# Two-layer graph network, 32 graphs on one core: X's float16 halves transposed by a DMA in place of TensorE

## The chip, the cores and the metric

One core of one Trainium2 chip runs the whole program. The time is the device time in microseconds. The kernel before takes 415.51 us, the median of three runs (415.18 to 415.59).

## The reference, cut to what matters

There are 32 independent graphs. Each has 256 nodes with 256 features (`x`) and a weighted adjacency `A` of 256 x 256, all float32.

```python
# layer 0
y = x @ w;  s = y @ a                       # s: one number per node
E = exp(leaky(tanh((s_i + s_j) / 8) * 8, 0.1)) * A
h = (E / rowsum(E) * rowsum(A)) @ x @ w
x1 = layernorm(x + h)
# layer 1
si, sj = (x1 @ Wv + bv) @ aw halves
E1 = exp(leaky(sj_j + si_i + ab, 0.2)) * A
T  = E1 / (rowsum(E1) + 1e-12)
H  = x1 @ W0 + b0 + (T @ x1) @ W1 + b1 + (T @ (T @ x1)) @ W2 + b2
out = layernorm(x1 + relu(H))
```

The kernel computes `H` by Horner's rule: `G = x1 @ W2`, `U = T @ G + x1 @ W1`, `T @ U + x1 @ W0 + b`. The score columns of `si` and `sj` are folded into two extra columns of the product with W2. For `x1 @ W` the layer's input is needed with features on the partitions (transposed); it is split into two float16 halves, high and low, and so are the weights, and three float16 products (high-high, high-low, low-high) give a product of nearly float32's precision.

## The kernel before, in words

A graph's 256 rows lie on 128 partitions, two rows each (T = 2); its 256 features are C = 2 blocks of 128. Each step of the algorithm is a small function with one graph as its argument, issued on one engine. Each function waits on counting semaphores for what it needs, and signals one when done. The order of the steps on each engine is written out by hand or by a search: a `straight` list for the first graphs, a `steady` list that a hardware loop runs over (3 turns of an eight-fold unrolled body, so 24 rounds), and a `straight` list for the last graphs. In a `steady` list `(step, back)` means: in round r this step is for graph r - back. Engines don't wait for rounds, only for semaphores, but each engine takes its own steps strictly in order.

The steps of one graph, in order of data:

- PE `embed` (y = x w and s; 8 matmuls, bank pY), DVE `s0_column`, ACT `keep_y`. SP `send_s0` writes the column s to DRAM and `spread_s0` reads it back along the free axis on all partitions. For the first four graphs TensorE spreads it instead (`diagonal_s0`, PE `spread_s0`).
- ACT `tanh`, DVE `leaky0`, ACT `exp_0`, POOL `times_adj0`, PE `attend0` (8 matmuls, pY). ACT `sum_adj` gives the adjacency's row sums.
- DVE `residual0` (reciprocal, product, two scalar_tensor_tensor), `stats0`, `moments0`; POOL `std0` (variance + eps, then a power of -1/2); DVE `norm0` (line 768).
- PE `turn` (line 328): four float32 transposes of X1 into bank pT; ACT `high` (line 521) rounds pT x 2048 to float16; DVE `low` (line 785) takes the remainder.
- PE `weights2` (bank pX), `weights1` (p1), `weights0` (p0): 12 float16 matmuls each (line 338). DVE `s1_columns`, ACT `keep_G`, `keep_V1`, DVE `keep_V0`.
- SP `send_s1`, `spread_s1`; ACT `z`, DVE `leaky1`, ACT `exp_1`, POOL `times_adj1`.
- PE `hop1` (8 matmuls, pX), DVE `add_V1`, PE `hop2` (8 matmuls, pU), DVE `residual1`, `relu_add`, `stats1`, `moments1`, POOL `std1`, DVE `shift`, ACT `finish` and `store`.

The steady orders around the change are quoted in the diff below. TensorE's eight steps in a round are weights1, embed, turn, hop1, attend0, weights2, hop2, weights0. The loads of the first four graphs are issued by SyncE; all later ones (`next_xT`, `next_x`, `next_adj`, `next_rows`, 256 KB each) stand in ScalarE's order.

Of the kernel before, what the change touches and what calls it, by code (L numbers as in the profile page):

```python
# [11 lines left out]
F16 = mybir.dt.float16  # L12
U32 = mybir.dt.uint32
ALU = mybir.AluOpType
# [3 lines left out]
P = 128  # L18
SLOTS = 4
RING = 8  # L20
FIRST = 6
# [6 lines left out]
def graph_layers_kernel(nc, x, xT, adj, adjT, w, a, Wv, bv, aw, ab, Wk, bk, out):  # L28
# [10 lines left out]
    with ExitStack() as ctx:  # L39
# [64 lines left out]
        rstd0 = sb("rstd0", [P, SLOTS, T])  # L104
        waiter0 = sb("waiter0", [P, SLOTS, 1])
        waiter1 = sb("waiter1", [P, SLOTS, 1])
        XT = sb("XT", [P, 2, 2, C, T, P], F16)
# [22 lines left out]
        pT = ps("pT", [P, C, T, P])  # L130


        s0_banks = (p0[:, 0, :], p1[:, 0, :], pU[:, 0, :], p0[:, 1, :])
        s1_banks = {0: pU[:, 0, :], 1: pU[:, 0, :], B - 3: pY[:, 0, 0:N], B - 2: pY[:, 0, 0:N], B - 1: pY[:, 0, 0:N]}
# [23 lines left out]
        high_ready, low_ready, turned = sem("high_ready"), sem("low_ready"), sem("turned")  # L158
# [8 lines left out]
        shift_ready = sem("shift_ready")  # L167
# [5 lines left out]
        class Graph:  # L173


            def __init__(self, q, u, back):
                turns, self.place = divmod(u - back, RING)
                self.q = q + turns
                self.slot, self.half = self.place % SLOTS, self.place % 2
                self.number = self.q * RING + self.place  # L180
# [74 lines left out]
        def _(sp):  # L255
            sp.dma_start(w_a[:, :, 0:D], w.rearrange("(p c) o -> p c o", c=C)).then_inc(ld_w, 16)

            def xT_first(g):
                load_xT(sp, g)

            def x_first(g):
                load_x(sp, g)

            def adj_first(g):
                load_adj(sp, g)

            def rows_first(g):
                load_rows(sp, g)

# [13 lines left out]
            def spread_s1(g):  # L283
# [3 lines left out]


            straight(((xT_first, 0), (xT_first, 1), (rows_first, 0), (adj_first, 0), (xT_first, 2), (x_first, 0),
                      (xT_first, 3), (rows_first, 1), (adj_first, 1), (x_first, 1), (rows_first, 2), (adj_first, 2),  # L290
                      (x_first, 2), (rows_first, 3), (adj_first, 3), (x_first, 3), (send_s0, 4), (spread_s0, 4),
                      (send_s0, 5), (send_s1, 2)))
            steady(sp, ((spread_s0, 1), (send_s0, 0), (spread_s1, 4), (send_s1, 3)))
            straight(((spread_s0, -3), (send_s0, -2), (spread_s1, -6), (spread_s0, -2), (send_s1, -5),
                      (spread_s1, -5), (send_s0, -1), (send_s1, -4), (spread_s0, -1), (spread_s1, -4)), B)

        @block.tensor
        def _(pe):
# [44 lines left out]
            def weights2(g, bank_sem=U_ready, ahead=-2):  # L343
                done(pe, low_ready, g)
                freed(pe, g, bank_sem, ahead)
                weigh(g, pX, 0, D + 2, weighed2)

            def weights1(g, bank_sem=V1_kept, ahead=-1):
                first(pe, low_ready, g)
# [3 lines left out]
            def weights0(g, bank_sem=V0_kept, ahead=-1):  # L353
                first(pe, low_ready, g)
# [3 lines left out]
            def hop1(g, bank_sem=G_kept, ahead=1):  # L358
# [37 lines left out]
            def turn_top():  # L396

                pe.wait_ge(top_ready, 1)
                nc.tensor.transpose(pT[0:K + 1, 0, 0, :], top[:, :], identity32[:, :]).then_inc(top_turned, 1)

            def spread_top():

                pe.wait_ge(top_scaled, 1)
                nc.tensor.matmul(pT[:, 0, 1, 0:K + 1], ones[0:K + 1, :], top_diagonal[:, :], start=True, stop=True)\
                    .then_inc(top_spread, 1)
# [10 lines left out]
            def stay_warm(products):  # L416

                for _ in range(products):
# [7 lines left out]
                      (spread_s0, 1, None), (embed, 3, y_kept, -2), (attend0, 0), (turn_top, None),  # L426
                      (spread_s0, 2, None), (spread_top, None), (embed, 4, h_ready, -4), (attend0, 1),
                      (spread_s0, 3, tanh0, -3), (need_scales, None), (turn, 0, None), (attend0, 2), (need_W10, None),
                      (weights1, 0, tanh0, 1), (need_W2, None), (weights2, 0, h_ready, 1), (weights0, 0, tanh0, 3),
                      (turn, 1), (spread_s1, 0, tanh0, 2), (embed, 5), (weights2, 1, G_kept, -1), (weights0, 1),  # L430
                      (turn, 2), (hop1, 0), (spread_s1, 1, z1, -1), (attend0, 3), (weights2, 2), (hop2, 0, z1, 1),
                      (weights0, 2)))
            steady(pe, ((weights1, 5), (embed, 0), (turn, 3), (hop1, 5), (attend0, 2), (weights2, 3), (hop2, 5),
                        (weights0, 3)))
            straight(((embed, -2), (weights1, -7), (turn, -5), (hop1, -7), (attend0, -4), (weights2, -5),
# [468 lines left out]
```

## Time and profile before

| | |
|---|---|
| median of three runs | 415.51 us |
| the profiled execution's own time | 415.27 us |
| its span, first to last instruction | 413.3 us |
| mean granted TensorE clock | 0.992 |
| busy, TensorE matmul | 386.0 us (93%) |
| busy, VectorE | 334.8 us (81%) |
| busy, ScalarE | 227.2 us (55%) |
| busy, GpSimd | 159.9 us (39%) |
| DMA | 51.70 MB, mean 125 GB/s |

How to read it: PE is TensorE's matmul, PEld its weight load, DVE is VectorE, ACT ScalarE, POOL GpSimd, SP SyncE; a q behind a name is that engine's sequencer, which issues DMAs. `L338` is line 338 of the kernel. Matmuls overlap, so a row's duration is longer than the distance from one start to the next; stages on TensorE are best measured from start to start. `x8` at a row's end counts the instructions merged in it, and `[0.23 <-DVE X L768]` says that the engine was idle for 0.23 us before it, until line 768 on VectorE was done. The granted clock 1.0 is 2.4 GHz.

### The profile page before, as it was taken

The numbers are of one execution on the slowest core, as the hardware profiler recorded it, in microseconds if no ns is written. First come the engines' busy times: TensorE is split into PE (matmuls) and PEld (weight loads), VectorE is DVE, ScalarE is ACT, GpSimd is POOL, SyncE is SP. The second block draws the span as 40 slices with busy tenths as digits, with TensorE's granted clock in tenths as the row PEclk, the third lists the DMA queues.
The fourth block names the chain that finished last, engine by engine and source line by source line (L and its number), as shares of the span: only waits on it lengthen the run. The fifth ranks groups of instructions, "written<-read, shape, count | busy, mean of one in ns | idle before, by whom it ended". The sixth has DMA issues, their size and how long they took to land.

```text
span 413.3 us, 7802 instructions
## 1 busy us (share of the span) xinstructions
PE 386.0 (93%) x2383; PEld 327.4 (79%) x2383; DVE 334.8 (81%) x1013; ACT 227.2 (55%) x517; POOL 159.9 (39%) x205
## 2 busy tenths in 40 slices
PE   8578999999999999999999999999999999999882
PEld 8467888888888888888888888888888888888771
DVE  0849888888888888888888888888888878968984
ACT  1545565556565655655565556565655565447334
POOL 0232244443334444433344434334444433523431
PEclk9989999999999999999999999999999999999998
DMA  6955356764567445573465554672558642101012
GB/s 212 387 201 117 71 86 145 146 130 153 147 100 112 143 140 152 130 149 126 95 125 147 142 148 131 152 112 95 143 137 137 149 143 26 40 14 39 17 62 102
DMA packets 40948, 51.70 MB, mean 125 GB/s; under 512 B 11616, under 2 KB 20192, under 8 KB 40928
## 3 DMA queue, kind: packets, MB, share of 16 engines
q10 hardware_dynamic: 22512, 39.72, 38.3%
q1 hardware_dynamic: 18416, 11.73, 11.9%
q8 instruction: 10, 0.16, 0.2%
q14 instruction: 10, 0.08, 0.1%
HBM read 42.99 MB, written 8.44 MB: 124 GB/s over the span
## 4 chain that ended last, share of the span: by engine, by line
PE 47%; DVE 22%; POOL 18%; ACT 5%; issue 4%; DMA 3%; ACTq 1%; POOLq 0%; DVEq 0%
PE pX L365 13%; PE pY L318 12%; DVE X L768 11%; PE pX L338 8%; POOL E L614 7%; POOL rstd L605 6%; PE pT L328 5%; PE pU L375 4%; DVE E L775 4%; POOL var L603 4%; ACT E L490 3%; DMA bk_all<-in_bk 3%; PE p L338 3%; DVE X L725 2%; PE pY L306 1%
## 5 line engine op out<-in xcount | busy, mean ns | idle before, releaser
L614 POOL TENSOR_TENSOR E<-E,adj_in 128x512 f32<-128x512 f32 x32 | 41.7, 1304 | 141.1 <-ACT E L490 141.1
L338 PE MATMUL p<-Wh,XT 128*128 128x256 f16 x512 | 90.4, 272 | 0.4 <-issue 0.4
L338 PE MATMUL p<-Wl,XT 128*128 128x256 f16 x256 | 69.5, 271 | 0.0
L318 PE MATMUL pY<-y,E 128*128 128x257 f32 x248 | 60.7, 388 | 4.8 <-POOL E L614 4.7
L365 PE MATMUL pX<-G,E 128*128 128x257 f32 x256 | 61.4, 382 | 2.4 <-DVE U L759 1.1
L375 PE MATMUL pU<-U,E 128*128 128x256 f32 x256 | 60.8, 380 | 0.1
L768 DVE TENSOR_SCALAR X<-X,mv,rstd 128x256 f32<-128x256 f32 x64 | 48.9, 803 | 14.8 <-POOL rstd L605 14.6
L318 PEld LDWEIGHTS pY<-y,E 128*128 128x128 f32 x248 | 49.2, 200 | 11.2 <-POOL E L614 5.3
L306 PE MATMUL pY<-w_a,xT_in 128*128 128x257 f32 x240 | 57.4, 381 | 0.2 <-DMA xT_in<-in_xT 0.2
L338 PEld LDWEIGHTS p<-Wh,XT 128*128 128x128 f16 x512 | 49.4, 96 | 7.5 <-issue 0.8
L605 POOL TENSOR_TENSOR rstd<-var,minus_half 128x2 f32<-128x2 f32 x64 | 53.1, 830 | 5.0
L365 PEld LDWEIGHTS pX<-G,E 128*128 128x128 f32 x256 | 47.8, 196 | 7.9 <-issue 2.2
L375 PEld LDWEIGHTS pU<-U,E 128*128 128x128 f32 x256 | 48.0, 196 | 4.5 <-DVE U L759 0.3
L618 POOL TENSOR_TENSOR E<-E,adj_in 128x512 f32<-128x512 f32 x32 | 41.3, 1290 | 22.9 <-ACT E L517 22.9
L306 PEld LDWEIGHTS pY<-w_a,xT_in 128*128 128x128 f32 x240 | 44.6, 196 | 4.5 <-issue 0.3
L521 ACT ACTIVATE XT<-pT 128x512 f16<-128x512 f32 x32 | 19.1, 596 | 52.1 <-PE pT L328 52.1
L338 PE MATMUL pX<-Wh,XT 128*128 128x258 f16 x256 | 47.4, 273 | 0.1
L603 POOL TENSOR_TENSOR var<-mv,eps 128x2 f32<-128x2 f32 x64 | 22.7, 355 | 63.2 <-DVE mv L747 62.8
L490 ACT ACTIVATE E<-E 128x512 f32<-128x512 f32 x32 | 20.2, 630 | 47.6 <-DVE E L775 47.6
L537 ACT ACTIVATE res<-H,shift,rstd 128x256 f32<-128x256 f32 x64 | 34.8, 592 | 16.8 <-DVE shift L821 16.3
L517 ACT ACTIVATE E<-E 128x512 f32<-128x512 f32 x32 | 20.2, 630 | 34.2 <-DVE E L780 34.1
L338 PE MATMUL pX<-Wl,XT 128*128 128x258 f16 x128 | 34.9, 272 | 0.0
(94 smaller groups left out, 611.8 us busy)
## 6 DMA issues: line engine op xcount, KB each, us to landing
result<-res ACTq DMA_DIRECT2D x32, 256.0 KB, 4.4
xT_in<-in_xT ACTq DMA_DIRECT2D x28, 256.0 KB, 4.9
adj_in<-in_adjT ACTq DMA_DIRECT2D x28, 256.0 KB, 4.9
adj_rows<-in_adj ACTq DMA_DIRECT2D x28, 256.0 KB, 3.8
x_in<-in_x ACTq DMA_DIRECT2D x28, 256.0 KB, 4.6
s_all<-s_row SPq DMA_DIRECT2D x55, 128.0 KB, 4.0
xT_in<-in_xT SPq DMA_DIRECT2D x4, 256.0 KB, 7.9
adj_rows<-in_adj SPq DMA_DIRECT2D x4, 256.0 KB, 11.7
```

The lines of the kernel that those rows point to most:

```text
L306: last = nc.tensor.matmul(bank[:, t, 0:D + 1], xT_in[:, g.slot, c, t:N:T], w_a[:, c, :], start=(c == 0), stop=(c == C - 1))
L318: last = nc.tensor.matmul(bank[:, t, 0:D + 1], E0[:, g.slot, j, t:N:T], y[:, g.slot, j, :], start=(j == 0), stop=(j == T - 1))
L338: last = nc.tensor.matmul(bank[:, t, 0:hi - lo], XT[:, g.half, xp, c, t, :], wp[:, c, lo:hi], start=(n == 0), stop=(n == 3 * C - 1))
L365: last = nc.tensor.matmul(pX[:, t, 0:D + 1], E1[:, g.slot, j, t:N:T], G[:, g.slot, j, :], start=(j == 0), stop=(j == T - 1))
L375: last = nc.tensor.matmul(pU[:, t, :], E1[:, g.slot, j, t:N:T], U[:, g.slot, j, :], start=(j == 0), stop=(j == T - 1))
L490: nc.scalar.activation(E0[:, g.slot], E0[:, g.slot], ACT.Exp, scale=8.0).then_inc(exp0, 1)
L537: last = nc.scalar.activation(res[:, g.slot, t, :], H[:, g.slot, t, :], ACT.Identity, bias=shift1[:, g.slot, t:t + 1], scale=rstd1[:, g.sl ...
L603: nc.gpsimd.tensor_tensor(var[:, g.slot], mv[:, g.slot, :, 1], eps[:, :], ALU.add).then_inc(var_ready, 1)
L605: nc.gpsimd.tensor_tensor(rstd[:, g.slot], var[:, g.slot], minus_half[:, :], ALU.pow)\
L614: nc.gpsimd.tensor_tensor(E0[:, g.slot], E0[:, g.slot], adj_in[:, g.place], ALU.mult).then_inc(E0_ready, 1)
L618: nc.gpsimd.tensor_tensor(E1[:, g.slot], E1[:, g.slot], adj_in[:, g.place], ALU.mult).then_inc(E1_ready, 1)
L768: last = nc.vector.tensor_scalar(X1[:, g.place, t, :], X1[:, g.place, t, :], mv0[:, g.slot, t, 0:1], rstd0[:, g.slot, t:t + 1], ALU.subtra ...
```

## The change: what it does

X1 is no longer transposed in float32 on TensorE and then split. It is split first and then transposed:

- ACT `high` and DVE `low` write the two float16 halves of X1, from SBUF, to a new tile X16 (four slots).
- SP `turn` waits for `low` and issues one `dma_start_transpose` from X16 (128 x 1024 float16, eight blocks of 128 x 128, 256 KB) to XT, SBUF to SBUF. XT now has four slots in place of two. The weights wait for this DMA (`turned`).
- `norm0` moves from VectorE to ScalarE: `X1 * rstd + (-mean * rstd)`; VectorE computes the second term in a new small step `shift0`. `relu_add` now waits for X1 explicitly.
- All later loads are issued by SyncE instead of ScalarE.
- Bank pT is gone; its place is taken by pS, used for the spread rows at start and end and for the weights' scales.
- All orders are new. FIRST is 7 instead of 6: the steady loop begins one graph later. On TensorE the last hops of a graph are six rounds behind its embed instead of five, and weights2 four instead of three. On GpSimd `sum_bias` moves from first to fifth place.

```diff
-FIRST = 6
+FIRST = 7
...
-        XT = sb("XT", [P, 2, 2, C, T, P], F16)
+        X16 = sb("X16", [P, SLOTS, 2, T, D], F16)
+        XT = sb("XT", [P, SLOTS, 2, T, C, P], F16)
...
+            def turn(g):
+
+                done(sp, low_ready, g)
+                sp.sem_inc(turn_begun, 1)
+                sp.dma_start_transpose(XT[:, g.slot].rearrange("p k t c n -> p (k t c) n"),
+                                       X16[:, g.slot].rearrange("p k t d -> p (k t d)"))\
+                    .then_inc(turned[g.slot], 16)
...
-            steady(sp, ((spread_s0, 1), (send_s0, 0), (spread_s1, 4), (send_s1, 3)))
+            steady(sp, ((next_xT, -1), (next_rows, -1), (send_s1, 4), (next_x, -1), (next_adj, 0), (send_s0, 0),
+                        (turn, 3), (spread_s1, 4), (spread_s0, 0)))
...
-            def turn(g, bank_sem=low_ready, ahead=-1):
-
-                done(pe, X1_ready, g)
-                freed(pe, g, bank_sem, ahead)
-                for c in range(C):
-                    for t in range(T):
-                        last = nc.tensor.transpose(pT[:, c, t, :], X1[:, g.place, t, c * P:(c + 1) * P],
-                                                   identity32[:, :])
-                last.then_inc(turned, 1)
...
-                            last = nc.tensor.matmul(bank[:, t, 0:hi - lo], XT[:, g.half, xp, c, t, :],
+                            last = nc.tensor.matmul(bank[:, t, 0:hi - lo], XT[:, g.slot, xp, t, c, :],
                                                     wp[:, c, lo:hi], start=(n == 0), stop=(n == 3 * C - 1))
...
-            def weights2(g, bank_sem=U_ready, ahead=-2):
-                done(pe, low_ready, g)
+            def weights2(g, bank_sem=U_ready, ahead=-3):
+                landed(pe, turned, g)
...
-            steady(pe, ((weights1, 5), (embed, 0), (turn, 3), (hop1, 5), (attend0, 2), (weights2, 3), (hop2, 5),
-                        (weights0, 3)))
+            steady(pe, ((weights2, 4), (embed, 0), (hop1, 6), (attend0, 2), (weights1, 4), (hop2, 6), (weights0, 4)))
...
+            def norm0(g):
+
+                done(act, shift0_ready, g)
+                for t in range(T):
+                    last = nc.scalar.activation(X1[:, g.place, t, :], X1[:, g.place, t, :], ACT.Identity,
+                                                bias=minus_mean0[:, g.slot, t:t + 1], scale=rstd0[:, g.slot, t:t + 1])
+                last.then_inc(X1_ready, 1)
...
-                done(act, turned, g)
-                nc.scalar.activation(XT[:, g.half, 0], pT[:, :, :, :], ACT.Copy, scale=X_SCALE).then_inc(high_ready, 1)
+                done(act, X1_ready, g)
+                nc.scalar.activation(X16[:, g.slot, 0], X1[:, g.place], ACT.Copy, scale=X_SCALE)\
+                    .then_inc(high_ready, 1)
...
-            steady(act, ((exp_1, 5), (keep_G, 4), (keep_V1, 5), (next_rows, -2), (high, 3), (keep_y, 0), (finish, 6),
-                         (sum_adj, -1), (tanh, 1), (next_adj, -2), (store, 6), (next_x, -1), (next_xT, -2),
-                         (exp_0, 1), (z, 4)))
+            steady(act, ((tanh, 1), (finish, 7), (exp_0, 1), (z, 5), (sum_adj, 0), (store, 7), (exp_1, 5), (norm0, 2),
+                         (keep_G, 3), (high, 2), (keep_V1, 4), (keep_y, -1)))
...
-            straight(((sum_bias, None), (times_adj0, 0), (times_adj0, 1), (std0, 0), (times_adj0, 2), (std0, 1),
-                      (std0, 2), (times_adj1, 0), (times_adj0, 3), (times_adj0, 4)))
-            steady(pool, ((std0, 3), (times_adj1, 5), (std1, 6), (times_adj0, 1)))
+            straight(((times_adj0, 0), (times_adj0, 1), (std0, 0), (times_adj0, 2), (sum_bias, None), (std0, 1),
+                      (times_adj0, 3), (std0, 2), (std0, 3), (times_adj1, 0), (times_adj0, 4)))
+            steady(pool, ((times_adj0, 2), (std0, 3), (times_adj1, 6), (std1, 7)))
...
-            def norm0(g):
+            def shift0(g):
 
                 done(dve, rstd0_ready, g)
-                for t in range(T):
-                    last = nc.vector.tensor_scalar(X1[:, g.place, t, :], X1[:, g.place, t, :], mv0[:, g.slot, t, 0:1],
-                                                   rstd0[:, g.slot, t:t + 1], ALU.subtract, ALU.mult)
-                last.then_inc(X1_ready, 1)
+                nc.vector.scalar_tensor_tensor(out=minus_mean0[:, g.slot], in0=mv0[:, g.slot, :, 0], scalar=-1.0,
+                                               in1=rstd0[:, g.slot], op0=ALU.mult, op1=ALU.mult)\
+                    .then_inc(shift0_ready, 1)
...
-                nc.vector.scalar_tensor_tensor(out=XT[:, g.half, 1], in0=pT[:, :, :, :], scalar=X_SCALE,
-                                               in1=XT[:, g.half, 0], op0=ALU.mult, op1=ALU.subtract)\
+                nc.vector.scalar_tensor_tensor(out=X16[:, g.slot, 1], in0=X1[:, g.place], scalar=X_SCALE,
+                                               in1=X16[:, g.slot, 0], op0=ALU.mult, op1=ALU.subtract)\
...
                 done(dve, H_ready, g)
+                done(dve, X1_ready, g)
...
-            steady(dve, ((s1_columns, 4), (leaky0, 2), (stats0, 3), (residual1, 6), (moments0, 3), (leaky1, 5),
-                         (relu_add, 6), (norm0, 3), (stats1, 6), (moments1, 6), (s0_column, 0), (keep_V0, 4),
-                         (shift, 6), (low, 3), (add_V1, 5), (residual0, 2)))
+            steady(dve, ((leaky0, 2), (residual0, 3), (stats0, 3), (moments0, 3), (leaky1, 6), (residual1, 7),
+                         (shift0, 3), (relu_add, 7), (s1_columns, 4), (stats1, 7), (moments1, 7), (s0_column, 0),
+                         (low, 3), (keep_V0, 5), (shift, 7), (add_V1, 6)))
...
             straight(((embed, 0, None), (embed, 1, None), (spread_s0, 0, None), (embed, 2, y_kept, -2),
+                      (spread_s0, 1, None), (embed, 3, y_kept, -2), (attend0, 0), (spread_s0, 2, None),
+                      (turn_top, 0, tanh0, 0), (attend0, 1), (embed, 4, h_ready, -4), (spread_top, 0, top_scaled, 0),
+                      (spread_s0, 3, None), (attend0, 2), (embed, 5), (need_W2, None), (weights2, 0, h_ready, 1),
+                      (attend0, 3), (need_W10, None), (weights1, 0, tanh0, 2), (weights0, 0, tanh0, 1),
+                      (spread_s1, 0, up_ready, 0), (weights2, 1, G_kept, -1), (embed, 6), (weights1, 1),
+                      (weights2, 2, G_kept, -1), (weights0, 1), (spread_s1, 1, z1, -1), (hop1, 0), (attend0, 4),
+                      (weights1, 2), (hop2, 0, tanh0, 3), (weights0, 2)))
...
+            straight(((weights2, -5), (embed, -1), (weights0, -5), (attend0, -3), (hop1, -7), (weights1, -5),
+                      (attend0, -2, h_ready, -1), (weights2, -4), (weights0, -4), (hop2, -7), (hop1, -6),
+                      (weights1, -4), (attend0, -1, h_ready, -1), (weights2, -3), (hop2, -6), (hop1, -5),
+                      (spread_s1, -3, z1, -28), (weights1, -3), (weights0, -3), (weights2, -2), (hop2, -5),
+                      (hop1, -4), (weights1, -2), (spread_s1, -2, z1, -1), (weights2, -1), (hop2, -4), (hop1, -3),
+                      (spread_s1, -1, z1, -1), (weights0, -2), (hop1, -2, U_ready, -1), (hop2, -3), (weights1, -1),
+                      (hop1, -1, U_ready, -1), (hop2, -2), (weights0, -1), (hop2, -1)), B)
 
```

## Rows read from the trace of the kernel before

**Rows 1.** Page, busy time of each engine; page, TensorE's busy tenths in 40 slices.

```profile
PE 386.0 (93%) x2383; PEld 327.4 (79%) x2383; DVE 334.8 (81%) x1013; ACT 227.2 (55%) x517; POOL 159.9 (39%) x205
...
PE   8578999999999999999999999999999999999882
```

**Rows 2.** Chain of waits, 199.9 to 212 us: start, us, engine, what it writes, line.

```profile
199.89 0.66 PE pT L328 x4
...
208.32 0.58 POOL var L603
...
208.97 1.03 POOL rstd L605
...
210.03 1.68 DVE X L768 x2
...
211.76 0.66 PE pT L328 x4
```

**Rows 3.** Timeline, TensorE, 212 to 224 us: start, us, engine, line, operation.

```profile
212.25 1.91 PE L365 MATMUL pX<-G,E 128*128 128x257 f32 x8
...
214.00 1.90 PE L318 MATMUL pY<-y,E 128*128 128x257 f32 x8
...
215.81 0.27 PE L338 MATMUL pX<-Wh,XT 128*128 128x258 f16 x1
...
217.13 1.90 PE L375 MATMUL pU<-U,E 128*128 128x256 f32 x8
...
218.86 0.27 PE L338 MATMUL p<-Wh,XT 128*128 128x256 f16 x1
...
221.48 1.91 PE L306 MATMUL pY<-w_a,xT_in 128*128 128x257 f32 x8
...
223.62 0.66 PE L328 MATMUL pT<-identity,X 128*128 128x128 f32 x4 [0.23 <-DVE X L768]
```

**Rows 4.** Waits of TensorE, 60 to 335 us: total us, times, longest.

```profile
PE pT L328 <- DVE X L768: 6.0, 23, 0.3
```

**Rows 5.** Windows: stretch, length, busy PE, PEld, DVE, ACT, POOL, clock, DMA share, GB/s.

```profile
180.00:240.00 60.00, 58.74 (x366) 49.63 (x366) 50.81 (x152) 35.49 (x84) 24.99 (x30) 1.00 0.55 133
```

**Rows 6.** Groups by line: busy us, mean ns, idle before.

```profile
L768 DVE TENSOR_SCALAR X<-X,mv,rstd 128x256 f32<-128x256 f32 x64 | 48.9, 803 | 14.8 <-POOL rstd L605 14.6
...
L537 ACT ACTIVATE res<-H,shift,rstd 128x256 f32<-128x256 f32 x64 | 34.8, 592 | 16.8 <-DVE shift L821 16.3 <-ACT res L537 0.5
...
L521 ACT ACTIVATE XT<-pT 128x512 f16<-128x512 f32 x32 | 19.1, 596 | 52.1 <-PE pT L328 52.1
...
L785 DVE SCALAR_TENSOR_TENSOR XT<-pT,XT 128x512 f16<-128x512 f32 x32 | 21.9, 686 | 4.6 <-ACT XT L521 4.6
```

**Rows 7.** Timeline, GpSimd, 201 us.

```profile
201.13 0.69 POOL L605 TENSOR_TENSOR rstd<-var,minus_half 128x2 f32<-128x2 f32 x1
```

**Rows 8.** DMA issues: KB each, median us from issue to landing.

```profile
xT_in<-in_xT ACTq DMA_DIRECT2D x28, 256.0 KB, 4.9
...
s_row<-s SPq DMA_DIRECT2D x55, 1.0 KB, 4.3
...
xT_in<-in_xT SPq DMA_DIRECT2D x4, 256.0 KB, 7.9
...
adj_in<-in_adjT SPq DMA_DIRECT2D x4, 256.0 KB, 12.5
```

**Rows 9.** Timeline, start of the kernel.

```profile
3.42 0.60 SPq L245 DMA_DIRECT2D adj_in<-in_adjT  x1
...
18.24 0.73 POOL L596 TENSOR_TENSOR b_sum<-bk_all 128x256 f32<-128x256 f32 x1 [16.46 <-DMA bk_all<-in_bk]
...
21.55 3.48 PE L318 MATMUL pY<-y,E 128*128 128x257 f32 x8 [4.29 <-POOL E L614]
...
35.28 0.27 PE L338 MATMUL p<-Wh,XT 128*128 128x256 f16 x1 [0.45 <-issue]
```

**Rows 10.** Windows, 20 to 30 us, columns as in rows 5.

```profile
20.00:30.00 10.00, 7.20 (x28) 6.00 (x29) 4.57 (x20) 4.33 (x11) 3.81 (x4) 0.83 0.64 234
```

More of the change, by code:

```diff
@@ L178, in __init__ @@
                 self.q = q + turns
-                self.slot, self.half = self.place % SLOTS, self.place % 2
+                self.slot = self.place % SLOTS
                 self.number = self.q * RING + self.place
@@ L348, in weights1 @@
             def weights1(g, bank_sem=V1_kept, ahead=-1):
-                first(pe, low_ready, g)
+                landed(pe, turned, g)
                 freed(pe, g, bank_sem, ahead)
@@ L353, in weights0, with hop1 @@
             def weights0(g, bank_sem=V0_kept, ahead=-1):
-                first(pe, low_ready, g)
+                landed(pe, turned, g)
                 freed(pe, g, bank_sem, ahead)
                 weigh(g, p0, 2 * D + 2, 3 * D + 2, weighed0)
-            def hop1(g, bank_sem=G_kept, ahead=1):
+            def hop1(g, bank_sem=G_kept, ahead=2):
                 done(pe, E1_ready, g)
@@ L394, in spread_s1, with turn_top, spread_top @@
                 last.then_inc(row1_spread, 1)
[L396 removed]
+            def turn_top(g, bank_sem, ahead=0):
+                freed(pe, g, bank_sem, ahead)
                 pe.wait_ge(top_ready, 1)
[L399 to L401 removed]
+                nc.tensor.transpose(pS[0:K + 1, 0:P], top[:, :], identity32[:, :]).then_inc(top_turned, 1)
+            def spread_top(g, bank_sem, ahead=0):
+                freed(pe, g, bank_sem, ahead)
                 pe.wait_ge(top_scaled, 1)
[L404 removed]
+                nc.tensor.matmul(pS[:, P:P + K + 1], ones[0:K + 1, :], top_diagonal[:, :], start=True, stop=True)\
                     .then_inc(top_spread, 1)
@@ L425, in _ @@
             straight(((embed, 0, None), (embed, 1, None), (spread_s0, 0, None), (embed, 2, y_kept, -2),
[L426 to L429, printed above, removed]
@@ new lines, in _ @@
+            straight(((keep_y, 0), (tanh_first, 0), (keep_y, 1), (exp_0, 0), (keep_y, 2), (tanh_first, 1),
+                      (sum_adj, 0), (exp_0, 1), (keep_y, 3), (sum_adj, 1), (tanh_first, 2), (sum_adj, 2), (exp_0, 2),
+                      (norm0, 0), (high, 0), (keep_y, 4), (tanh_first, 3), (sum_adj, 3), (high_W2, None), (exp_0, 3),
+                      (high_W10, None), (norm0, 1), (high, 1), (keep_y, 5), (norm0, 2), (high, 2), (tanh, 4),
+                      (keep_G, 0), (sum_adj, 4), (z_spread, 0), (keep_V1, 0), (exp_1, 0), (keep_G, 1), (exp_0, 4),
+                      (sum_adj, 5), (norm0, 3), (keep_G, 2), (high, 3), (keep_V1, 1), (keep_y, 6), (tanh, 5),
+                      (sum_adj, 6), (exp_0, 5), (z_spread, 1), (keep_V1, 2), (exp_1, 1), (norm0, 4), (keep_G, 3),
+                      (high, 4), (keep_y, 7)))
@@ new lines, in _ @@
+            straight(((s0_column, 0), (diagonal_s0, 0), (products_sj, None), (s0_column, 1), (diagonal_s0, 1),
+                      (leaky0, 0), (products_si, None), (s0_column, 2), (largest_entries, None), (leaky0, 1),
+                      (s0_column, 3), (diagonal_s0, 2), (residual0, 0), (top_of_all, None), (stats0, 0),
+                      (moments0, 0), (leaky0, 2), (diagonal_s0, 3), (shift0, 0), (residual0, 1), (s0_column, 4),
+                      (stats0, 1), (low, 0), (scales, None), (leaky0, 3), (moments0, 1), (residual0, 2), (shift0, 1),
+                      (low_W2, None), (stats0, 2), (moments0, 2), (s0_column, 5), (low, 1), (low_W10, None),
+                      (shift0, 2), (bias_of_s1, None), (s1_columns, 0), (diagonal_s1, 0), (low, 2), (residual0, 3),
+                      (leaky0, 4), (stats0, 3), (leaky1, 0), (s1_columns, 1), (moments0, 3), (shift0, 3),
+                      (need_b_sum, None), (keep_V0, 0), (diagonal_s1, 1), (s1_columns, 2), (s0_column, 6), (low, 3),
+                      (keep_V0, 1), (add_V1, 0)))
```

135 lines of the change are left out of this document (50 added, 85 removed).

## The prediction, before the result was known

> **What bounds the kernel now.** I read the page's busy shares first. TensorE is busy 93% of the span [rows 1], and its digits read 9 from the fifth slice to the last but three, so there are three parts: a start, 24 equal rounds of the steady loop, an end. Then I followed the chain of waits through one round [rows 2]: it runs from one transpose at 199.89 to the next at 211.76, 11.87 us, over hop1, attend0, residual0, leaky0, exp_0, times_adj0, std0 (208.32 and 208.97), norm0 (210.03) and back to `turn`. So this is a ring, closed by `turn` on TensorE. The third view is TensorE's own order in the next round [rows 3]: four stages of eight float32 matmuls start 1.75 us apart from what follows (212.25 to 214.00), three of twelve float16 matmuls take 1.31 each (215.81 to 217.13 holds one, 218.86 to 221.48 two), and from embed's start at 221.48 to the transposes at 223.62 are 2.14: 1.75 of embed and 0.39 of waiting and restart. From 211.76 to 212.25 are the transposes' 0.49. Between 60 and 335 us the transpose's wait for norm0, 6.0 us in 23 cases, is the only TensorE wait that the view lists [rows 4]. A round is thus 4 x 1.75 + 3 x 1.31 = 10.93 of work that stays and 0.9 that hangs on `turn` (with 0.04 of rounding and restart). VectorE is busy 50.81 of 60 us, 10.05 a round, ScalarE 35.49 (7.0), GpSimd 24.99 (4.9) [rows 5].
>
> **The steady rounds.** `turn`'s four transposes and the wait before them leave TensorE. Nothing takes their place there except, where the order fails, a wait for `turned`. Without one the round is 10.93; I add 0.12 for handoffs between seven stages and get 11.05. Saved: 24 x (11.87 - 11.05) = 19.7 us.
>
> What moves: norm0 goes from VectorE (803 ns each, 1.6 a round) to ScalarE, where the same form in `finish` takes 592 [rows 6]. VectorE gains one `shift0` on 128x2 elements, at most 0.2. So VectorE has about 8.6 us of work a round. ScalarE has 7.0 + 1.2 = 8.2. Both are covered by TensorE's 10.93. `high` and `low` now read SBUF instead of PSUM; they were 596 and 686 ns [rows 6]. Nothing in these rows says that a source in SBUF costs more; bounds are 0.1 either way for each, hidden on engines with two idle us. GpSimd has the same instructions. Its `rstd` takes 0.69 when alone (201.13) and 1.03 when VectorE works beside it (208.97) [rows 2, 7]; with norm0 off VectorE this should not worsen.
>
> Loads: four of 256 KB leave ScalarE's queue for SyncE's, five with the transpose. In a round the DMA engines are busy 0.55 of 11.87, 6.5 us, for 133 GB/s x 11.87 = 1.58 MB [rows 5]. Another 256 KB raises this in proportion to 7.6 of 11.05, 0.69: covered, if transposed bytes cost no more than plain ones. On SyncE each wait now holds up everything behind it. Behind `turn` (which waits for low) stand spread_s1 and spread_s0 and, behind their wait for a sent row, the next loads. tanh, z and the next embeds wait for these. A row now also travels behind two loads in its queue. A sent row took 4.3 to land [rows 8] and its spread about as much; add 2 us for queueing to each and the row needs 12.6, while the order leaves nearly two rounds (22 us) between embed and its attend0, less about 5 for tanh, leaky0, exp_0 and times_adj0. The loads are issued about two rounds ahead of use. I cost these at nothing; if the cover fails, it is as the second rival below.
>
> **The term that decides** is L, from the issue of the transpose to its landing. In the new order weights2 opens TensorE's round, embed follows, VectorE does s0_column and then low, SyncE issues turn, and weights2 of the next round waits for it. That is a ring of one round: 1.31 + 1.75 + 0.2 for the pipeline's end + 0.15 s0_column + 0.69 low + 0.1 for handoffs = 4.2, plus L. It costs nothing up to L = 11.05 - 4.2 = 6.8, and the whole saving is gone (round 11.87) at L = 7.7. No row of before shows a DMA transpose. Below: the 4.3 us of the 1 KB row [rows 8], as it is hard to see how 256 KB land sooner. Near: 256 KB of xT in the steady loop, 4.9. Above: 7.9 for xT and 12.5 for adj_in, issued on SyncE into the burst of the start [rows 8]. I take 5, the steady row, because the queue in steady rounds has two loads ahead of the transpose and not ten; slack 1.8.
>
> The Trainium skill speaks against it: "VectorE: DVE Perf Modes", section "The three transpose paths", puts one 128x128 block of 16-bit data through the DMA crossbar at 1,309 ns against 390 on TensorE. The transpose here has eight such blocks; in series, as an estimate from that page, L would be 10.5 us, the round 14.7, and the kernel some 88 us slower than my forecast. "Advanced Engine Details and Errata", section "X-Bar Transpose (TRN2)", on the other hand says that on trn2 a DMA transpose is as fast as a plain DMA, which would be L near the 4.9 of a plain load. No run here has shown either so far.
>
> **Start and end.** Eight graphs are turned outside the loop: 8 x 0.49, four transposes and nothing waited for, is 3.9 us off TensorE. In the start of before, GpSimd's sum_bias stands first and waits 16.5 us for bk_all; times_adj0 of graph 0 stands behind it, and attend0 starts only at 21.55 after 4.29 of idleness, and takes 3.48 instead of 1.9 [rows 9], as the granted clock is 0.83 over those ten us, a mix of 2.4 and 1.2 GHz [rows 10]. In the new order times_adj0 comes first. Its adjacency block, issued at 3.42 as before [rows 9], with the 12.5 of adj_in in its queue [rows 8], lands about 16 us in, so attend0 can follow embed of graph 3 at about 17.5: some 4 us earlier and about 1.6 less for the clock. Against that, first weights after low(0) wait L = 5 plus norm0 and high on ScalarE (1.2 more than nothing beside them), where before only a transpose of 0.6 stood there; weights1(0) began at 35.28 [rows 9]. TensorE has work for most of it (embed 4 and 5, attend0 1 and 2). I take +3 for this: start in all -5.6 + 3, about -2.6. Bounds: -6 and +6. In the end the new order puts 15 us of other TensorE work between attend0 of the last graph and its weights2, against about 7 of chain plus L: nothing gained or lost; bounds +-3.
>
> **Sum** in the profiled execution: 413.3 - 19.7 - 3.9 - 2.6 = 387.1 us span. Its own time was 415.27, 2.0 above the span, and the median of the runs is 415.51, 0.2 higher still: 387.1 + 2.0 + 0.2 = 389.3, the forecast; its own range is 383 to 397.
>
> **Rivals.**
> - *VectorE becomes the bound.* Before, it did 10.05 in 11.87 and stood 1.8 in handoffs and waits. If these stay, it needs 8.6 + 1.8 = 10.4. But low now waits in VectorE's order for norm0 (two of 592), keep_G and high on ScalarE, and shift0 for std0. If half of norm0 and high (1.8) isn't covered by other VectorE work, the round is 11.3; if nothing is, 12.2. For it: VectorE had only 1.8 idle, and everything on it is in order. Against: relu_add, s1_columns and stats1 are placed beside norm0. At 11.5: 389.3 + 24 x 0.45 = 400; at 12.2 it would be 417.
> - *The transpose lands late (the slower side).* Mechanism: the ring of low, turn, weights2. From L = 7.7 on the kernel is slower in every steady round than it was. At the 7.9 of the xT loads on SyncE's queue the round is 12.1: 389.3 + 24 x 1.05 + 3 for the first graph = 418. At 12.5, 16.7 a round: 389.3 + 24 x 5.65 + 7.5 = 532. For it: nothing like it was measured here and it stands behind loads in its queue. Against: steady loads of the same size take 4.9.
> - *The gain is given back to SyncE.* Loads wait behind turn and the spreads; if xT or adjacency arrive a microsecond late each round, the round is near 11.9 and only start, end and transposes outside gain: 409 to 412.
> - *It isn't a transpose of one piece.* If 16-bit elements were moved one by one, the 0.69 share of the DMA engines would be passed at once, and all loads would be late: above 500.
>
> **Chances.** Forecast 0.62; VectorE as the bound 0.18 (nearly all of it still faster); late transpose 0.10; SyncE 0.07; element by element 0.03. The range for 8 in 10 is 382 to 404: the forecast's own range, and the VectorE rival up to a round of 11.6. What a measurement can tell from no change is about 0.2%, 0.8 us: faster 0.85, same 0.03, slower 0.12.
>
> **What the changed profile would show.** Right: no transposes on TensorE, rounds of 11.0 to 11.1, weights2 with no wait for the DMA, `turned` landing in 4 to 6.5 us, VectorE near 8.6 a round, attend0(0) before 19 us. The VectorE rival: rounds above 11.2 with TensorE waiting for s1_columns, keep_G, E or U. The late transpose: weights2 waiting for XT every round, and L above 6.8. I am wrong in the mechanism if the round isn't max(10.93 + handoffs, 4.2 + L), and in the sizes if start and end give or take more than 6.

## The result and the profile after

The changed kernel takes 390.28 us (median of four runs, 387.52 to 401.79) against 415.35 for the kernel before. The ratio is 0.9376, with a 95% interval from 0.928 to 0.947: 5 to 7% faster. The forecast was 389.3. One of the four runs, 401.79, shows a lower TensorE clock than the rest (0.981) and isn't in the ratio. The other three, 387.52, 387.57 and 392.99, also lie 5 us apart; the trace is of the first, with a span of 385.7.

The page of the changed kernel, first the busy times, then the tenths in 40 slices, then the two queues of DMA with packets, MB and share of the engines:

```profile
PE 365.5 (95%) x2255; PEld 317.3 (82%) x2255; DVE 321.7 (83%) x981; ACT 259.4 (67%) x581; POOL 151.6 (39%) x205
...
PE   8897999999989999999989999999999999999991
...
DMA  6989468999898798979699999599999896440122
...
q1 hardware_dynamic: 68336, 49.49, 73.1%
q10 hardware_dynamic: 6384, 10.36, 7.6%
```

TensorE lost 128 matmuls, ScalarE took over norm0 (517 to 581 instructions). New against [rows 1] are the 8s in TensorE's row in the middle of the kernel, and a DMA row full of 8s and 9s. The same in numbers, for 60 to 300 us (stretch, length, busy PE, PEld, DVE, ACT, POOL, clock, DMA share, GB/s), of the changed kernel:

```profile
60.00:300.00 240.00, 234.15 (x1451) 203.37 (x1450) 207.07 (x619) 169.84 (x385) 98.36 (x127) 1.00 0.94 163
```

The DMA share is 0.94, where [rows 5] had 0.55. The DMA issues (KB, median us to landing) answer to [rows 8]:

```profile
xT_in<-in_xT SPq DMA_DIRECT2D x32, 256.0 KB, 5.7
...
x_in<-in_x SPq DMA_DIRECT2D x32, 256.0 KB, 6.1
...
s_row<-s SPq DMA_DIRECT2D x55, 1.0 KB, 5.9
...
XT<-X SPq DMA_TRANSPOSE x32, 6.3
```

The transpose lands 6.3 us after its issue in the median (2.7 at the least, 8.6 at the most). TensorE's waits between 55 and 325 us, which in [rows 4] were all norm0's, are now nearly all the transpose's:

```profile
PE pX L343 <- DMA XT<-X: 4.8, 7, 1.8
PE pX L370 <- ACT G L529: 0.8, 1, 0.8
```

The list holds only the seven waits that the trace puts down to the transpose. The rounds tell the rest. Measured from one embed's start to the next they last 10.89 us where nothing is late; 13 of the 24 take that, eight take 11.0 to 11.8, and three 12.15, 12.51 and 12.81. The mean is 11.22; before it was 11.89. The chain of waits shows the longest:

```profile
190.92 1.76 PE pY L321 x8
192.68 0.03 issue
192.71 0.16 DVE s L825
192.86 0.61 DVE X L782
...
193.56 8.64 DMA XT<-X
202.20 0.05 issue
202.24 1.49 PE pX L343 x12
203.74 1.76 PE pY L321 x8
```

This is the ring of the prediction, step by step: embed, s0_column (L825), low (L782), the transpose, weights2, embed. From embed to embed it takes 8.64 for the transpose and 4.2 for all the rest, 12.81 us. The round of 12.15 just before it has another history:

```profile
159.09 6.64 DMA s_row<-s
...
165.75 7.14 DMA s_all<-s_row
...
178.24 1.23 DVE minus_mean L765
...
182.50 6.89 DMA XT<-X
```

Here the row of scores was late: 14 us passed from its issue to tanh. VectorE does its steps strictly in order, so leaky0, which waits for tanh, held up residual0 and with it shift0 (L765), norm0, high and low. The transpose went out 3.9 us after embed's start in place of 2.8.

Where the 27.6 us of the span went, by the start of the first embed in the steady loop (54.96 before, 55.98 after), with 24 times the mean round of 11.89 for the loop before:

| | before | after | difference |
|---|---|---|---|
| start | 54.96 | 55.98 | +1.0 |
| 24 rounds | 285.4 | 269.4 | -16.0 |
| end | 72.9 | 60.3 | -12.6 |

The loop begins one graph later in the changed kernel, so start and end must be read together: -11.6.

### The profile page after: what moved, and what is told of

Read it like the earlier page. It is cut to its first block, busy times and chain, and to the rows that moved or that the text cites. A ratio compares the mean times of both kernels' runs of the same rounds, so it can differ in the third digit from the quotient of the medians.

```text
span 385.7 us, 7707 instructions
## 1 busy us (share of the span) xinstructions
PE 365.5 (95%) x2255; PEld 317.3 (82%) x2255; DVE 321.7 (83%) x981; ACT 259.4 (67%) x581; POOL 151.6 (39%) x205
## 4 chain that ended last, share of the span: by engine, by line
PE 60%; DMA 26%; DVE 6%; issue 2%; ACT 2%; POOL 1%; SPq 1%; ACTq 1%; POOLq 0%
DMA XT<-X 17%; PE p L343 13%; PE pY L321 11%; PE pX L343 10%; PE pX L370 9%; PE pU L380 8%; PE pY L333 7%; DMA s_row<-s 4%; DMA W<-in_Wk 3%; DMA s_all<-s_row 2%; DVE X L782 2%; PE pX L333 1%; DVE X L723 1%; DVE minus_mean L765 1%; POOL rstd L603 1%
## 5 line engine op out<-in xcount | busy, mean ns | idle before, releaser
L343 PE MATMUL p<-Wh,XT 128*128 128x256 f16 x512 | 93.9, 272 | 0.0
L612 POOL TENSOR_TENSOR E<-E,adj_in 128x512 f32<-128x512 f32 x32 | 40.9, 1279 | 120.4 <-ACT E L489 120.4
L483 ACT ACTIVATE X<-X,minus_mean,rstd 128x256 f32<-128x256 f32 x64 | 35.0, 593 | 42.6 <-DVE minus_mean L765 42.5
L601 POOL TENSOR_TENSOR var<-mv,eps 128x2 f32<-128x2 f32 x64 | 23.8, 371 | 91.5 <-DVE mv L745 91.3
L333 PE MATMUL pY<-y,E 128*128 128x257 f32 x248 | 59.1, 380 | 0.2 <-POOL E L612 0.2
L370 PEld LDWEIGHTS pX<-G,E 128*128 128x128 f32 x256 | 49.5, 195 | 7.6 <-issue 2.1
L603 POOL TENSOR_TENSOR rstd<-var,minus_half 128x2 f32<-128x2 f32 x64 | 45.1, 704 | 5.0
L616 POOL TENSOR_TENSOR E<-E,adj_in 128x512 f32<-128x512 f32 x32 | 40.8, 1274 | 12.3 <-ACT E L516 12.3
L765 DVE SCALAR_TENSOR_TENSOR minus_mean<-mv,rstd 128x2 f32<-128x2 f32 x32 | 35.5, 1109 | 2.7 <-POOL rstd L603 2.3
L343 PEld LDWEIGHTS pX<-Wh,XT 128*128 128x128 f16 x256 | 24.8, 97 | 12.0 <-DMA XT<-X 6.6
L475 ACT ACTIVATE E<-s_all,s 128x256 f32<-128x256 f32 x56 | 25.3, 501 | 13.8 <-DMA s_all<-s_row 13.8
```

The lines of the kernel that those rows point to most:

```text
L333: last = nc.tensor.matmul(bank[:, t, 0:D + 1], E0[:, g.slot, j, t:N:T], y[:, g.slot, j, :], start=(j == 0), stop=(j == T - 1))
L343: last = nc.tensor.matmul(bank[:, t, 0:hi - lo], XT[:, g.slot, xp, t, c, :], wp[:, c, lo:hi], start=(n == 0), stop=(n == 3 * C - 1))
L370: last = nc.tensor.matmul(pX[:, t, 0:D + 1], E1[:, g.slot, j, t:N:T], G[:, g.slot, j, :], start=(j == 0), stop=(j == T - 1))
L475: last = nc.scalar.activation(E0[:, g.slot, j, :], row, ACT.Tanh, bias=s0[:, g.slot, j:j + 1])
L483: last = nc.scalar.activation(X1[:, g.place, t, :], X1[:, g.place, t, :], ACT.Identity, bias=minus_mean0[:, g.slot, t:t + 1], scale=rstd0[ ...
L603: nc.gpsimd.tensor_tensor(rstd[:, g.slot], var[:, g.slot], minus_half[:, :], ALU.pow)\
```

## The experiments

Times are medians of four runs unless said otherwise; a ratio is to the kernel before on the same chip.

**Is it the transpose that is slow, or its place?** A plain DMA of the same bytes in its place. It leaves out the transposing, so the output is wrong and only the time is read:

```diff
-                sp.dma_start_transpose(XT[:, g.slot].rearrange("p k t c n -> p (k t c) n"),
-                                       X16[:, g.slot].rearrange("p k t d -> p (k t d)"))\
+                sp.dma_start(XT[:, g.slot].rearrange("p k t c n -> p (k t c n)"),
+                             X16[:, g.slot].rearrange("p k t d -> p (k t d)"))\
```

> The transposing DMA is replaced by a plain DMA of the same 256 KB from X16 to XT; XT then holds untransposed halves, so only the time is read. Ring theory (a round is the larger of 10.89 us of TensorE work and 4.2 us plus L, the time from the transpose's issue to its landing, and the transpose's 256-byte pieces keep the DMA engines at a share of 0.95): L falls from 6.3 to about 5, the DMA share to 0.75, weights2 never waits for XT, all rounds are 10.89 and the time falls by 24 x 0.33 = 8 us, to about 380. Rival (the long rounds come from VectorE's or SyncE's order, not from the transpose): rounds stay at 11.2 on average and the time at 387 to 390.

Measured: 385.52 us, ratio 0.931 (0.926 to 0.936), between the two expectations; the interval overlaps the changed kernel's. The DMA share did fall, to 0.77, but the landing hardly: 6.1 in the median against 6.3.

```profile
XT<-X SPq DMA_DIRECT2D x32, 256.0 KB, 6.1
...
PE pX L343 <- DMA XT<-X: 3.4, 7, 0.7
```

So the part of my theory that blamed the 256-byte pieces for the late landing fell. A plain copy in this place is late too. What the transpose adds, in one trace of each, is a higher DMA share and a longer tail: 8.6 at most against 7.6.

**The place in the queue.** On SyncE, `next_x` and `next_adj` stand just ahead of `send_s0` and `turn`. Here they go behind:

```diff
-            steady(sp, ((next_xT, -1), (next_rows, -1), (send_s1, 4), (next_x, -1), (next_adj, 0), (send_s0, 0),
-                        (turn, 3), (spread_s1, 4), (spread_s0, 0)))
+            steady(sp, ((next_xT, -1), (next_rows, -1), (send_s1, 4), (send_s0, 0), (turn, 3), (next_x, -1),
+                        (next_adj, 0), (spread_s1, 4), (spread_s0, 0)))
```

> The changed kernel with next_x and next_adj issued behind the transpose on SyncE instead of ahead of it. Theory (a transpose is late when its packets share the engines with loads issued just ahead of it): L falls below 5.5 us, few waits for XT, 381 to 384 us. Rival (loads on either side in the same queue stretch it alike, as packets interleave): L stays at 6 to 7, 386 to 391.

Measured: 380.58 us, ratio 0.918 (0.915 to 0.921), its runs from 380.48 to 382.76. That is the theory's side, 0.4 below its range. The transpose's landing, and the same stretch as above:

```profile
XT<-X SPq DMA_TRANSPOSE x32, 3.7
...
60.00:300.00 240.00, 240.00 (x1499) 211.51 (x1499) 213.45 (x640) 173.63 (x398) 101.83 (x132) 1.00 0.66 169
```

TensorE is busy 240.00 of 240 us, no wait of it is listed there, and every round is 10.89 or 10.90. The same bytes now occupy the DMA engines for 0.66 instead of 0.94 of the time. So at least 0.28 of the 0.94 was not time that the bytes need; that it was packets waiting for each other is my reading. My 0.69, which came from bytes alone, fits this order and not the changed kernel's. It beats both kernels, and no other version here is faster beyond its interval.

**The loads on ScalarE's queue**, as in the kernel before, in the new orders:

```diff
-            steady(sp, ((next_xT, -1), (next_rows, -1), (send_s1, 4), (next_x, -1), (next_adj, 0), (send_s0, 0),
-                        (turn, 3), (spread_s1, 4), (spread_s0, 0)))
+            steady(sp, ((send_s1, 4), (send_s0, 0), (turn, 3), (spread_s1, 4), (spread_s0, 0)))
...
+            steady(act, ((next_xT, -1), (tanh, 1), (finish, 7), (next_rows, -1), (exp_0, 1), (z, 5), (next_x, -1),
+                         (sum_adj, 0), (store, 7), (exp_1, 5), (next_adj, 0), (norm0, 2),
```

> The steady loop's loads are issued by ScalarE again, in its own queue, about as early as before. If the transpose is late because the 16 DMA engines are shared and nearly full, L stays between 6 and 7 us and the time within 1% of the changed kernel's 387.5. Rival (it is late because it stands behind loads in SyncE's queue): L falls to 5 or less, all rounds are 10.89, the time about 380.

Measured: 382.87 us, ratio 0.922 (0.920 to 0.923). Neither expectation holds as written: L is still 6.1 in the median, as the first said, but never above 7.5, and the time fell, as the second said. The ring explains it: 4.2 + 6.1 is below 10.89, and only the few longest landings stretch a round (a landing of 7.18 gives one of 11.35). What counts is the tail of L, not its median. The loads still share the engines with the transpose, and the orders of issue show how:

```profile
201.75 0.37 ACTq L236 DMA_DIRECT2D xT_in<-in_xT  x1
202.28 1.24 SPq L277 DMA_TRANSPOSE XT<-X  x1
203.02 0.34 ACTq L254 DMA_DIRECT2D adj_rows<-in_adj  x1
```

A load goes out half a microsecond ahead of the transpose, on the other queue. So a load just ahead doesn't have to stand in the same queue for the transpose to land in 6.1, and the DMA share, 0.69 here, doesn't have to be near 1.

**Do transposes fill the engines?** A second transpose of each graph's halves behind the first, to a spare tile; once in the changed kernel's order, once with the loads behind:

```diff
+                landed(sp, turned_again, g, 1)
+                sp.sem_inc(turn_begun, 1)
+                sp.dma_start_transpose(XT_again[:, g.slot].rearrange("p k t c n -> p (k t c) n"),
+                                       X16[:, g.slot].rearrange("p k t d -> p (k t d)"))\
+                    .then_inc(turned_again[g.slot], 16)
```

> Behind each transpose a second one of the same halves to a spare tile, which nobody waits for in its round. If the DMA engines are nearly full (10.7 of 11.2 us in a round, and about 2.2 us of packets for a transpose), a round needs 12.9 us of them: rounds of 12.5 to 13.5, time 420 to 440. Rival (only the latency of the one transpose counts, the engines have room): rounds stay below 11.6 and the time below 397.

Measured in the changed kernel's order: 396.47 us, from 388.12 to 401.29. The runs lie too far apart for a ratio, so what the second transpose costs there stays open; none comes near the expected 420 to 440.

> A second transpose of each graph behind the first, as in the earlier run, but in the order with next_x and next_adj behind the transposes. If only a transpose that follows loads in the queue is late, and the engines have room (share 0.66 in this order), the first transpose still lands in about 3.7 us: 380 to 384 us, rounds 10.89. Rival (transposes fill the engines by themselves): 390 or more.

Measured with the loads behind: 380.71 us, ratio 0.916 (0.914 to 0.918), the same as with one transpose.

```profile
XT<-X SPq DMA_TRANSPOSE x32, 4.0
XT_again<-X SPq DMA_TRANSPOSE x32, 3.1
...
60.00:300.00 240.00, 240.00 (x1499) 211.33 (x1498) 213.49 (x640) 173.75 (x397) 102.15 (x133) 1.00 0.77 193
```

The share rises from 0.66 to 0.77: 0.11 x 10.89 = 1.2 us of all 16 engines for one transpose of 256 KB, and there is room for it. Together with the run that only moved two loads, which has the changed kernel's bytes and no wait, this puts the lateness in the changed kernel down to the order of issue, not to a lack of engine time.

**norm0 back on VectorE**, in shift0's place, and out of ScalarE's orders; once in each order of the loads:

```diff
                 done(dve, rstd0_ready, g)
-                nc.vector.scalar_tensor_tensor(out=minus_mean0[:, g.slot], in0=mv0[:, g.slot, :, 0], scalar=-1.0,
...
+                for t in range(T):
+                    last = nc.vector.tensor_scalar(X1[:, g.place, t, :], X1[:, g.place, t, :], mv0[:, g.slot, t, 0:1],
+                                                   rstd0[:, g.slot, t:t + 1], ALU.subtract, ALU.mult)
+                last.then_inc(X1_ready, 1)
```

> norm0 goes back to VectorE, in shift0's place; everything else is the changed kernel. Ring theory: norm0 isn't in the ring of low, turn and weights2 unless high becomes late; VectorE has about 0.5 us more in a round (1.67 for two norm0 against 1.1 for one shift0), ScalarE 1.1 less; rounds 11.2 to 11.4, time 386 to 393. Rival (VectorE is next in line and needed the relief): rounds above 11.6, 397 or more.

Measured: 401.07 us, ratio 0.965 (0.963 to 0.967). That is the rival's number. Of the profiled execution's 12.8 us more, 5.7 are in the start, 6.9 in the rounds. But the rounds aren't uniformly long, as a slow VectorE would make them: 13 of 24 are 10.9 to 11.0 and four are 12.5 to 14.1, with TensorE waiting for the transpose (9.9 us in seven waits). The next run tells the two apart.

> norm0 on VectorE in shift0's place, in the order with next_x and next_adj behind the transpose. If the 13 us that norm0 on VectorE cost were 6 in the start and 7 from transposes that went out later and landed late, the 7 vanish here: 385 to 389 us. Rival (VectorE itself is too slow with norm0): 393 or more.

Measured: 384.30 us, ratio 0.924 (0.921 to 0.927), 0.7 below the range expected, and TensorE busy without a gap in the same stretch:

```profile
60.00:300.00 240.00, 240.00 (x1498) 210.04 (x1497) 222.91 (x661) 151.45 (x352) 113.66 (x133) 1.00 0.65 169
```

VectorE carries norm0 in steady rounds of 10.9 at no cost (222.91 of 240 busy). What norm0 on VectorE cost in the rounds of the other order was lateness of `turn`, in issue (up to 1.1 us) and in landing (up to 9.5), that the ring passed on. Most of the start's loss stays: the loop begins at 61.81, against 57.00 without the edit.

**low earlier.** The obvious cure for the ring is to take low out of it. Steady loop: high ahead of keep_G, low ahead of s1_columns, turn ahead of send_s1:

```diff
-            steady(sp, ((next_xT, -1), (next_rows, -1), (send_s1, 4), (next_x, -1), (next_adj, 0), (send_s0, 0),
-                        (turn, 3), (spread_s1, 4), (spread_s0, 0)))
+            steady(sp, ((next_xT, -1), (next_rows, -1), (turn, 3), (send_s1, 4), (next_x, -1), (next_adj, 0),
+                        (send_s0, 0), (spread_s1, 4), (spread_s0, 0)))
...
-                         (keep_G, 3), (high, 2), (keep_V1, 4), (keep_y, -1)))
+                         (high, 2), (keep_G, 3), (keep_V1, 4), (keep_y, -1)))
...
-                         (shift0, 3), (relu_add, 7), (s1_columns, 4), (stats1, 7), (moments1, 7), (s0_column, 0),
-                         (low, 3), (keep_V0, 5), (shift, 7), (add_V1, 6)))
+                         (shift0, 3), (relu_add, 7), (low, 3), (s1_columns, 4), (stats1, 7), (moments1, 7),
+                         (s0_column, 0), (keep_V0, 5), (shift, 7), (add_V1, 6)))
```

> The changed kernel with high ahead of keep_G, low ahead of s1_columns, and turn ahead of send_s1 and of two loads in the steady loop (and high of graph 4 ahead of keep_G of graph 3 in the start). Ring theory: low no longer stands behind weights2 and embed of its own round, the transpose goes out about 2 us earlier and may take 8 us; all rounds 10.89, 379 to 382 us. Rival (VectorE and ScalarE are the next in line): s1_columns and keep_G get late and hop1 waits 0.3 us or more in every round, 388 or more.

Measured: 416.96 us (ten runs), ratio 1.003 (1.000 to 1.006). The whole gain is gone, far on the rival's side.

> As the previous kernel, but with the steady loop's loads on ScalarE's queue and turn first in SyncE's round. Ring theory: nothing left to wait for; rounds 10.89 without exception, 378.5 to 381 us, that is 1 to 4 us below the kernel with only the loads moved (382.9). Rival (VectorE's order is worse for it): 385 or more.

Measured: 415.70 us (ten runs), ratio 1.002 (1.000 to 1.003). The loads are on ScalarE's queue as in the run described earlier, turn is at the head of SyncE's round, no load goes out just ahead of it, and the transpose lands after 2.7 us. Still every round is 12.30 to 12.42. Its chain of waits over one round:

```profile
201.33 0.84 DVE H L809 x2
...
202.19 1.22 DVE minus_mean L777
...
203.43 1.10 ACT X L494 x2
...
204.56 0.64 ACT X L531
...
205.22 0.69 DVE X L794
205.91 0.14 DVE s L842
...
206.08 0.69 ACT G L540
...
206.91 1.98 PE pX L369 x8
208.89 1.74 PE pY L332 x8
210.63 1.31 PE p L342 x12
211.94 1.75 PE pU L379 x8
```

The lines are residual1, shift0, norm0, high, low, s1_columns, keep_G, hop1, attend0, weights1, hop2, and then residual1 again: a ring through VectorE and ScalarE, closed because s1_columns now stands behind low, and keep_G behind high. The rival of the first of the two expectations had named these engines; the theory that only the transpose's ring mattered fell here.

**sum_bias.** In the kernel before, moved behind std0 of graph 0:

```diff
-            straight(((sum_bias, None), (times_adj0, 0), (times_adj0, 1), (std0, 0), (times_adj0, 2), (std0, 1),
+            straight(((times_adj0, 0), (times_adj0, 1), (std0, 0), (sum_bias, None), (times_adj0, 2), (std0, 1),
```

> The kernel before with one edit: sum_bias moves from the head of GpSimd's order behind std0 of graph 0. Theory (the start of before lost time because times_adj0 of graph 0 stood behind the bias load): attend0 of graph 0 starts 3 to 4 us earlier and at the full clock; 409.5 to 412 us. Rival (the start is bound by the weights' scales and halves, so that TensorE waits there instead): 414.5 or more.

Measured: 410.80 us, ratio 0.989 (0.988 to 0.991): 4.5 us. attend0 of graph 0 starts at 17.05 and takes 1.91, against 21.55 and 3.48 in [rows 9].

In the changed kernel, moved back to the head:

```diff
-            straight(((times_adj0, 0), (times_adj0, 1), (std0, 0), (times_adj0, 2), (sum_bias, None), (std0, 1),
+            straight(((sum_bias, None), (times_adj0, 0), (times_adj0, 1), (std0, 0), (times_adj0, 2), (std0, 1),
```

> The changed kernel with sum_bias back at the head of GpSimd's order. The same edit the other way round took 4.5 us off the kernel before. Theory (the start's gain is sum_bias's place): attend0 of graph 0 waits until 21.5 us again, the steady loop starts 3 to 5 us later, 390.5 to 393 us. Rival (the new start order has other work there, or is bound by the first transpose): within 1 us of the changed kernel's 387.5.

Measured: 395.92 us, ratio 0.954 (0.952 to 0.956), more than expected. The loop begins 8.7 us later (64.66). Its windows from 20 to 40 us show why:

```profile
20.00:30.00 10.00, 8.68 (x35) 7.10 (x35) 5.66 (x17) 3.62 (x13) 4.73 (x5) 0.83 0.57 206
30.00:40.00 10.00, 5.51 (x12) 4.02 (x13) 7.60 (x30) 7.98 (x18) 2.45 (x5) 0.59 0.54 76
```

After the first wait of 4.43 us comes a second one, of 2.81 for keep_y, and the granted clock falls to 0.83 and then 0.59, that is, for much of these ten us to 1.2 GHz; attend0 of graph 2 takes 3.76 us in it instead of 1.9.

## Why the prediction was right, and where it was not

The total was 1 us off, but two of its terms were off by 4 to 5 us in opposite directions. That it came so close is luck; what bounds the kernel and the way in which a late transpose costs time were foreseen.

- *What bounds the kernel.* Right. `turn` and its wait were what stood between 10.9 and 11.87; without them, and with nothing late, a round is 10.89, as the run with two loads moved shows in every round. This is read from the traces: no run left `turn` on TensorE in the new orders.
- *Its own signs.* attend0 of graph 0 before 19 us and a landing of 4 to 6.5 us in the median came. Weights2 without a wait, rounds of 11.0 to 11.1 and VectorE near 8.6 us did not.
- *The steady rounds, -19.7.* Measured -16.0, again of two parts: with every round at 10.89 the loop would have saved 24.0 us, and the late rounds took 8.0 back. The 0.12 that I added for handoffs isn't there: TensorE's queue runs from stage to stage. The term L was mis-sized. I took 5 us from plain loads in the steady loop; it is 6.3 in the median and up to 8.6, and in 10 of the 24 rounds it is above the 6.8 that I worked out as the limit. That is the second rival, which I gave 0.10, in a mild form. I had written that two loads stand ahead of the transpose in its queue, and gave them no price. Yet the row of 4.9 us that I used had neighbours too:

```profile
203.31 0.36 ACTq L543 DMA_DIRECT2D result<-res  x1
203.77 0.44 ACTq L239 DMA_DIRECT2D x_in<-in_x  x1
204.31 0.41 ACTq L233 DMA_DIRECT2D xT_in<-in_xT  x1
```

  In the kernel before, a store and a load of 256 KB each go out within 1.0 us ahead of it. So a neighbour alone doesn't make a DMA late. The runs show that without a load just ahead the transpose lands in 2.7 to 3.7 us in the median; why such neighbours cost it, or a plain copy in its place, more than they cost a load stays open.
- *The ring.* The rule, round = the larger of TensorE's work and 4.2 + L, held within 0.1 us in 23 of the 24 rounds: 4.2 + 8.64 = 12.84 for a round of 12.81, and 4.2 + 7.20 = 11.40 for the next of 11.38. It missed the round of 12.15, for which it gives 11.1: the score row, which I had priced at 12.6 us and so cost at nothing, took 14 there, and VectorE passed it on to low. And it was an incomplete list of rings, as the rounds of 12.30 with low earlier show.
- *DMA share.* Predicted 0.69 from bytes, measured 0.94, and 0.66 with two loads moved. The bytes were right; that the order of issue changes the share for the same bytes was missed.
- *The Trainium skill's prices.* "VectorE: DVE Perf Modes", section "The three transpose paths", gives 1,309 ns for one 128x128 block, which I had put in series to 10.5 us. Eight blocks in one DMA landed in 2.7 us where nothing was in the way, and took 1.2 us of engine time: the measurement decides against reading the figure as a price per block. The Trainium skill's other rule, "Advanced Engine Details and Errata", section "X-Bar Transpose (TRN2)", that a transpose is as fast as a plain DMA, nearly agrees with this case: 6.3 against 6.1 us in the median in the same place, but 2.7 against 2.2 us at the least.
- *VectorE.* I had 8.6 us a round; it is 207.07/240 x 11.22 = 9.7. shift0, for which I allowed 0.2, takes 1109 ns on average; the last section shows why. With the two loads behind it cost nothing, as TensorE has no wait left. In the changed kernel VectorE held TensorE up in the round of 12.15 alone; the rival's ring exists, but binds only once low and high are put ahead. I also read [rows 7] wrongly: VectorE was at work beside the `rstd` of 0.69 too (line 791, from 200.74), so whether it works doesn't tell 0.69 from 1.03.
- *Start and end, -6.5 with the eight outer transposes.* Measured -11.6. sum_bias was right in place: attend0 of graph 0 starts at 16.57, where I had 17.5. The size depends on the order around it: -5.6 expected, -4.5 when done alone in the kernel before, 8.7 us of the start when undone in the changed kernel. The 1.6 that I counted for the clock didn't come. The window from 20 to 30 us again has 0.83, and the low clock has moved on to attend0 of graph 1, which takes 3.58 us from 20.92 on:

```profile
16.57 1.90 PE L333 MATMUL pY<-y,E 128*128 128x257 f32 x8
...
20.00:30.00 10.00, 8.56 (x32) 6.48 (x30) 8.92 (x33) 7.93 (x25) 5.27 (x8) 0.83 0.95 267
```

  The +3 for the first transpose was wrong: the first weights start at 33.24, two us before those of [rows 9] and after only 0.46 us of idleness, as the earlier start of everything ahead covered it. The end was costed at nothing either way but for its share of the outer transposes; how much of its 12.6 us is the better order and how much the loop's shift by one graph, no run separated.

## What to carry to other kernels

When a step leaves the bottleneck engine for a DMA, write down every ring that the new order closes, each with its own price, and compare the latency with the slack by its tail, not by its median: a landing of 6.3 us with a limit of 6.8 is already too long. Look at what is issued just ahead of the critical DMA, in its own queue and in the others, before anything else; moving two loads behind it took the profiled span from 385.7 to 378.8 us, more than any other edit tried on the changed kernel. A high DMA share need not mean full engines, so test it by reordering or by adding traffic. And look at the shortest and the longest of a group before pricing an instruction by its mean: the mean can be of two lengths, one of them a collision that stays when the instruction goes.

## What the runs showed that I had not expected

- The same 1.8 MB or so in a round made the 16 engines busy for 0.94 or 0.66 of the time, by the order of issue alone. At 0.94 they moved 163 GB/s; in the start, from 10 to 20 us, they moved 386.
- A VectorE instruction on 128x2 elements can take 1.2 us. In the changed kernel's timeline shift0 lies exactly over GpSimd's times_adj1:

```profile
200.34 1.26 POOL L616 TENSOR_TENSOR E<-E,adj_in 128x512 f32<-128x512 f32 x1
...
200.41 1.21 DVE L765 SCALAR_TENSOR_TENSOR minus_mean<-mv,rstd 128x2 f32<-128x2 f32 x1
```

  Both end together. So it is in 29 of the 32 cases: shift0 takes 1.2 us, over one of GpSimd's products of 128x512. In the other three, as at 35.53, GpSimd is idle and the same instruction takes 0.16. The norm0 of before shows the same in the least, the median and the greatest ns of its row:

```profile
L768 DVE TENSOR_SCALAR X<-X,mv,rstd x64: 401/410/1362, 30.3 to 390.1; 128x256 f32<-128x256 f32 x64
```

  The 803 ns of [rows 6], from which I took 1.6 us a round, is a mean of two lengths. In every steady round the first of the two instructions starts beside times_adj1 and takes 1.35, and the second, with GpSimd idle, 0.40. Moved to ScalarE, norm0 frees 1.75 us of VectorE, but shift0 inherits the collision and takes 1.2 of them back. That GpSimd's product holds VectorE up is inferred from these cases; no run varied it alone.
- The sequencer of SyncE holds the transpose's issue for 1.24 us in the median, against 0.33 to 0.38 for a load.
